# A four-layer graph network on eight cores: every engine's order of work set anew, one GpSimd product moved to ScalarE

### What is the reference?

```python
# layer 1: three-hop diffusion with attention
Xw = h @ Wv + bv; e = leaky_relu(sj[:, None, :] + si[:, :, None] + ab, 0.2)   # sj, si: Xw times the halves of aw
alpha = A * exp(e); transition = alpha / (sum(alpha, -1) + 1e-12)
H = sum_k (transition^k h) @ Wk[k] + bk[k]          # k = 0, 1, 2
x = x + relu(H)
# layer 2: x = x + relu(concat(h, (A h) / max(deg, eps)) @ W.T)
# layer 3: An = dh (A + I) dh, dh = rsqrt(deg + 1);  x = x + relu(An h kernel + bias)
# layer 4: s = (h @ w) @ a; T = exp(leaky(8 tanh((s + s.T) / 8), 0.1)) * A, rows scaled to sum to deg
x = x + T h w
```

### What does the change do?

GpSimd's product `trans` becomes one ScalarE copy with a per-row scale for each graph. The low parts of all seven weight blocks are made by VectorE (`DVE_SPLITS` 3 to 7), none by GpSimd. For pair 0 the step `w10` is split by chunk of the weight, the second chunk being a step `w10c`. The lists of all engines, the banks and the warm-ups are new.

```diff
-DVE_SPLITS = 3
+DVE_SPLITS = 7
 PE_ORDER
-    "w10": [8, 10, 23, 25, 50, 62, 80, 85],
+    "w10": [7, 10, 24, 25, 49, 59, 84, 85],
+    "w10c": [11],
-    "trT": [11, 14, 26, 27, 46, 57, 82, 84],
+    "trT": [13, 15, 26, 28, 54, 60, 86, 88],
 ACT_ORDER
+    "trans": [21, 22, 41, 42, 75, 81, 111, 112],
-    "trt": [21, 23, 40, 41, 64, 76, 101, 102],
+    "trt": [23, 25, 43, 44, 78, 84, 118, 119],
 DVE_ORDER
-    "wlo_d": [14, 19, 20],
+    "wlo_d": [15, 18, 19, 62, 71, 89, 188],
-    "att": [23, 32, 57, 64, 91, 108, 143, 148],
-    "rrow": [29, 34, 63, 65, 93, 112, 144, 161],
+    "att": [29, 31, 64, 68, 107, 113, 164, 165],
+    "rrow": [30, 32, 66, 69, 109, 117, 166, 169],
 POOL_ORDER
-    "trans": [5, 6, 11, 12, 27, 53, 68, 72],
-    "wlo": [17, 21, 39, 71],
-    "am": [9, 18, 24, 25, 26, 70, 76, 77],
+    "am": [5, 9, 14, 15, 30, 43, 60, 69],
...
-WARM_UPS = {('sconst', 0): 4, ('turn0', 0): 8, ('turn0', 1): 4, ('score', 0): 3, ('turn0', 2): 2}
+WARM_UPS = {('sconst', 0): 7, ('turn0', 0): 12, ('turn0', 1): 4, ('score', 0): 4, ('turn0', 2): 2}
...
-            def trans_(p, lo, hi):
-                wait(pool, "rrow0", G * p + hi)
-                wait(pool, "trans_t_ps", G * (p - RING) + hi)
-                pool.tensor_tensor(trans[:, p % RING, lo:hi, :], alpha0[:, p % RING, lo:hi, :], per_row(rrow0[:, p, lo:hi]),
-                                   ALU.mult).then_inc(done["trans"], hi - lo)
...
+            def trans_(p, lo, hi):
+                wait(act, "rrow0", G * p + hi)
+                wait(act, "trans_t_ps", G * (p - RING) + hi)
+                for b in range(lo, hi):
+                    last = act.activation(trans[:, p % RING, b, :], alpha0[:, p % RING, b, :], ACT.Copy,
+                                          scale=rrow0[:, p, b:b + 1])
+                last.then_inc(done["trans"], hi - lo)
...
+            def w10_part(p, lo, hi, chunk):
+                for b in range(lo, hi):
+                    for i, (left, right) in enumerate(((h0t_hi, wts_hi), (h0t_hi, wts_lo), (h0t_lo, wts_hi))):
+                        pe.matmul(of_graph("w10", p, b, 0, 2 * feat), left[:, p % RING, chunk, b, :], right[:, W10 + chunk, :],
+                                  start=(chunk == 0 and i == 0), stop=False, skip_group_check=True)
...
             def w10(p, lo, hi):
 
                 bank_free("w10", p, lo, hi, ("x1", G * p + hi))
-                if p == 0 and lo == 0:
+                wait(pe, "h0t_lo", G * p + hi)
+                if p == 0:
+                    wait(pe, f"wts_lo{W10}", 1)
+                    w10_part(p, lo, hi, 0)
+                    return
```

More of the change, by code:

```diff
@@ L25 @@
 W2, W10, WL1, WGCN, WATT = 0, 1, 3, 5, 6
-DVE_SPLITS = 3
+DVE_SPLITS = 7
 SP_ORDER = {
     "ldsm": [0],
-    "ldx": [(1, 2), 3, 9, 11, 20, 22, 24, 27],
-    "ldw": [4, 7, 8, 16, 17, 18, 19],
+    "ldx": [(1, 2), 3, 9, 10, 11, 19, 20, 27],
+    "ldw": [4, 7, 8, 14, 22, 25, 26],
     "ldwv": [5],
     "ldbk": [6],
-    "ldgb": [10],
-    "ldwa": [12],
-    "lda": [13, 14, 15, 21, 23, 25, 26, 28],
+    "lda": [12, 13, 16, 17, 18, 23, 24, 28],
+    "ldgb": [15],
+    "ldwa": [21],
     "out": [29, 30, 31, 32, 33, 34, 35],
@@ L42 @@
     "sconst": [0],
-    "turn0": [(1, 2), 4, 12, 13, 28, 29, 60, 63],
+    "turn0": [(1, 2), 4, 12, 14, 27, 29, 58, 62],
     "score": [3],
[3 rows of a table removed]
-    "trT": [11, 14, 26, 27, 46, 57, 82, 84],
[L49 to L53, removed]
[3 rows of a table removed]
-    "wgcn": [68, 71, 77, 78, 96, 111, 116, 117],
-    "s4row": [81, 90, 102, 114, 115, 121, 123, (126, 127)],
@@ L59 @@
-    "agg4": [93, 101, 106, 118, 119, 124, 128, (130, 131)],
-    "watt": [109, 110, 120, 122, 125, 129, 132, (133, 134)],
[4 rows of a table added]
+    "trT": [13, 15, 26, 28, 54, 60, 86, 88],
+    "tin": [16, 17, 30, 31, 57, 63, 89, 90],
+    "tout": [18, 21, 32, 35, 61, 68, 91, 92],
+    "amT": [33, 38, 47, 50, 71, 76, 98, 102],
[4 rows of a table added]
+    "wgcn": [66, 67, 72, 80, 101, 112, 116, 117],
+    "late": [78],
+    "s4row": [82, 83, 99, 108, 114, 122, 123, (127, 128)],
+    "agg4": [93, 96, 110, 118, 119, 125, 129, (131, 132)],
+    "watt": [111, 120, 121, 124, 126, 130, 133, (134, 135)],
@@ L61 @@
 }
 ACT_ORDER = {
-    "h0": [(0, 1), 5, 19, 20, 34, 39, 72, 77],
-    "whi": [2, 9, 10, 29, 36, 52, 85],
-    "h0hi": [(3, 4), 8, 22, 24, 42, 43, 78, 81],
+    "h0": [(0, 1), 5, 19, 20, 39, 40, 67, 83],
+    "h0hi": [(2, 3), 7, 24, 28, 45, 46, 82, 90],
+    "whi": [4, 8, 10, 37, 38, 50, 51],
     "uhi": [6],
-    "bhi": [7],
[4 rows of a table removed]
-    "trt": [21, 23, 40, 41, 64, 76, 101, 102],
-    "inner": [25, 26, 44, 45, 73, 84, 108, 111],
-    "amt": [37, 54, 60, 65, 87, 109, 121, 132],
-    "h2": [46, 47, 62, 63, 82, 104, 119, 120],
@@ L77 @@
-    "h2hi": [49, 53, 68, 69, 88, 110, 122, 123],
-    "later": [50],
-    "hwagg": [58, 59, 70, 71, 99, 118, 129, 131],
[4 rows of a table removed]
[L84 to L87, removed]
+    "s0c": [9, 12, 30, 31, 58, 60, 94, 97],
+    "bhi": [11],
[3 rows of a table added]
+    "trans": [21, 22, 41, 42, 75, 81, 111, 112],
+    "trt": [23, 25, 43, 44, 78, 84, 118, 119],
+    "inner": [26, 27, 47, 49, 79, 89, 121, 122],
@@ new lines @@
+    "h2": [48, 52, 61, 64, 92, 117, 127, 128],
+    "h2hi": [53, 55, 70, 71, 99, 120, 129, 136],
+    "amt": [54, 56, 69, 73, 93, 102, 131, 138],
+    "hwagg": [59, 63, 74, 77, 106, 125, 139, 140],
+    "h3": [76, 85, 86, 88, 123, 141, 146, 147],
+    "a3hi": [80, 87, 91, 101, 126, 142, 149, 151],
+    "later": [100],
+    "h4": [104, 105, 124, 137, 145, 155, 157, (165, 166)],
+    "th": [109, 110, 130, 143, 150, 158, 162, (168, 169)],
+    "lth": [113, 114, 132, 144, 153, 159, 163, (170, 172)],
@@ L88 @@
+    "e4": [115, 116, 133, 152, 154, 160, 164, (171, 174)],
+    "a4hi": [134, 135, 148, 156, 161, 167, 173, (175, 176)],
+    "outl": [177],
 }
 DVE_ORDER = {
[5 rows of a table removed]
-    "wlo_d": [14, 19, 20],
-    "ulo": [15],
-    "consts": [16],
-    "blo": [17],
-    "att": [23, 32, 57, 64, 91, 108, 143, 148],
-    "deg": [27, 28, 39, 54, 58, 60, 61, 84],
-    "rrow": [29, 34, 63, 65, 93, 112, 144, 161],
-    "degmax": [36, 40, 45, 59, 79, 81, 110, 111],
-    "rdeg": [38, 48, 76, 80, 88, 138, 149, 170],
[12 rows of a table removed]
-    "gpre": [133, 150, 153, 155, 195, 230, 236, 241],
[10 rows of a table removed]
[4 rows of a table added]
@@ L128 @@
+    "consts": [11],
+    "h0lo": [(13, 14), 17, 36, 40, 74, 75, 135, 136],
+    "wlo_d": [15, 18, 19, 62, 71, 89, 188],
+    "ulo": [16],
+    "blo": [21],
+    "att": [29, 31, 64, 68, 107, 113, 164, 165],
+    "rrow": [30, 32, 66, 69, 109, 117, 166, 169],
+    "deg": [33, 34, 35, 46, 56, 86, 97, 116],
+    "degmax": [38, 44, 48, 57, 93, 94, 106, 177],
+    "rdeg": [41, 49, 51, 77, 98, 111, 115, 193],
[12 rows of a table added]
+    "gpre": [138, 140, 153, 167, 205, 232, 239, 243],
[10 rows of a table added]
 }
 POOL_ORDER = {
-    "rstd0": [(0, 1), 2, 3, 4, 7, 8, 23, 54],
@@ L132 @@
-    "trans": [5, 6, 11, 12, 27, 53, 68, 72],
-    "am": [9, 18, 24, 25, 26, 70, 76, 77],
-    "self": [10, 16, 48, 50, 57, 80, 85, 86],
-    "rstd2": [13, 14, 33, 34, 56, 73, 84, 87],
-    "deg1": [15, 19, 29, 30, 31, 32, 36, 60],
-    "wlo": [17, 21, 39, 71],
[L138 to L142, removed]
[3 rows of a table removed]
[3 rows of a table added]
+    "self": [12, 24, 29, 48, 49, 53, 71, 77],
[4 rows of a table added]
@@ L146 @@
+    "gscale": [27, 40, 41, 47, 59, 81, 86, 88],
+    "resc": [32, 39, 44, 45, 72, 73, 79, 80],
[3 rows of a table added]
 }
 BANK = {
-    "score": [6],
+    "score": [0],
     "sconst": [0],
     "late": [1],
[3 rows of a table removed]
-    "trT": [0, 7, 0, 7, 7, 4, 4, 1],
-    "w10": [(2, 3), (4, 5), (1, 2), (3, 4), (0, 1), (4, 5), (6, 7), (2, 3)],
-    "amT": [0, 4, 4, 2, 3, 0, 7, 7],
[3 rows of a table removed]
[L161 to L164, removed]
-}
@@ L167 @@
-WARM_UPS = {('sconst', 0): 4, ('turn0', 0): 8, ('turn0', 1): 4, ('score', 0): 3, ('turn0', 2): 2}
-WARM_BANK = 4
[3 rows of a table added]
+    "trT": [2, 7, 5, 2, 4, 4, 2, 5],
+    "w10": [(4, 5), (0, 1), (6, 7), (0, 1), (6, 7), (0, 1), (0, 1), (6, 7)],
+    "amT": [5, 5, 3, 1, 0, 4, 2, 7],
[3 rows of a table added]
+    "wgcn": [2, 5, 1, 2, 4, 1, 1, 7],
+    "s4row": [3, 5, 7, 6, 3, 0, 0, (1, 4)],
+    "agg4": [3, 6, 0, 6, 1, 0, 5, (2, 3)],
+    "watt": [(2, 3), (2, 3), (4, 5), (6, 7), (2, 3), (0, 1), (4, 5), (2, 3)],
+}
+WARM_UPS = {('sconst', 0): 7, ('turn0', 0): 12, ('turn0', 1): 4, ('score', 0): 4, ('turn0', 2): 2}
@@ L170, in in_order @@
+WARM_BANK = 7
 def in_order(timetable):
@@ L447, in sc4 @@
                 pool.tensor_tensor(scale4[:, p, lo:hi], rrow4[:, p, lo:hi], deg[:, p, lo:hi], ALU.mult).then_inc(done["scale4"], hi - lo)
-            steps = {"wlo": wlo, "gscale": gscale, "trans": trans_, "deg1": deg1, "dh": dh_, "am": am,
+            steps = {"wlo": wlo, "gscale": gscale, "deg1": deg1, "dh": dh_, "am": am,
                      "self": selfm, "resc": resc, "gt": gt, "al4": al4, "sc4": sc4}
```

(23 more changed lines are left out.)

### What does the profiler show before the change?

The page is one execution under the profiler, slowest core; times in us unless marked ns, Lnnn a source line. Parts: engine busy times, 40 slices in busy tenths (PEclk is TensorE's granted clock), DMA queues, the critical chain, the costliest instruction groups (busy, mean ns, idle before and its releaser), DMA issues. The chain is left out here.

```text
span 158.4 us, 3268 instructions; the slowest of 8 cores (157.1 to 158.4 us)
## 1 busy us (share of the span) xinstructions
PE 147.6 (93%) x908; PEld 131.4 (83%) x908; DVE 113.9 (72%) x429; ACT 93.7 (59%) x216; POOL 66.9 (42%) x131
## 2 busy tenths in 40 slices
PE   7999999999999999999999996999699999949992
PEld 7989889888898888878999985878588998939891
DVE  0347556685994286167576998779789999999793
ACT  3157576496786472476787303956755758367820
POOL 3210060055794864931922506854504271624230
PEclk9999999999999999999999999999999999996998
DMA  4899994000000000000000000000000012002115
GB/s 63 178 271 228 307 240 146 2 0 0 4 2 2 0 0 4 0 0 0 4 2 0 2 0 0 0 4 0 2 0 6 0 66 68 4 0 68 66 66 199
DMA packets 6253, 7.94 MB, mean 50 GB/s; under 512 B 726, under 2 KB 4188, under 8 KB 6236
## 3 DMA queue, kind: packets, MB, share of 16 engines
q1 hardware_dynamic: 6092, 7.62, 17.6%
q10 hardware_dynamic: 144, 0.13, 0.2%
HBM read 5.65 MB, written 2.10 MB: 49 GB/s over the span
## 5 line engine op out<-in xcount | busy, mean ns | idle before, releaser
L391 POOL TENSOR_TENSOR rstd<-var_eps,minus_half 128x2 f32<-128x2 f32 (+1 forms) x34 | 23.2, 684 | 57.2 <-DVE var_eps L640 55.9
L469 ACT ACTIVATE h_of<-xs,shift,rstd 128x256 f32<-128x256 f32 x48 | 26.1, 596 | 13.7 <-DVE shift L645 13.3
L629 DVE BATCH_NORM_STATS2 stats<-xs 128x6 f32<-128x256 f32 x64 | 23.3, 411 | 7.3 <-DMA xs<-in_x 7.3
L810 PE MATMUL banks<-wts_hi,agg_hi 128*128 128x256 f32 x64 | 19.1, 299 | 0.3 <-DVE agg_lo L700 0.3
L810 PE MATMUL banks<-wts_hi,agg_lo 128*128 128x256 f32 x64 | 18.2, 285 | 0.0
L810 PE MATMUL banks<-wts_lo,agg_hi 128*128 128x256 f32 x64 | 18.2, 284 | 0.0
L645 DVE SCALAR_TENSOR_TENSOR shift<-moments,rstd 128x2 f32<-128x2 f32 (+1 forms) x26 | 8.6, 333 | 9.1 <-POOL rstd L391 9.0
L810 PE MATMUL banks<-wts_hi,h0t_hi 128*128 128x512 f32 x32 | 13.4, 418 | 0.0
L810 PE MATMUL banks<-wts_hi,h2t_hi 128*128 128x512 f32 x32 | 13.0, 407 | 0.0
L810 PEld LDWEIGHTS banks<-wts_hi,agg_hi 128*128 128x128 f32 x64 | 12.3, 192 | 0.8 <-issue 0.5
L558 ACT CAST agg_hi<-banks 128x512 fp32r<-128x512 f32 (+1 forms) x17 | 9.3, 557 | 6.3 <-issue 3.7
(11 more groups left out here) (106 smaller groups left out, 400.0 us busy)
## 6 DMA issues: line engine op xcount, KB each, us to landing
xs<-in_x SPq DMA_DIRECT2D x7, 256.0 KB, 7.1
wts<-in_w SPq DMA_DIRECT2D x7, 256.0 KB, 8.0
out<-xs SPq DMA_DIRECT2D x7, 256.0 KB, 2.1
adj_sb<-in_adj SPq DMA_DIRECT2D x8, 128.0 KB, 7.1
xs<-in_x SPq DMA_DIRECT2D x2, 128.0 KB, 3.0
wv_t_sb<-in_wv_t SPq DMA_DIRECT2D x1, 256.0 KB, 7.1
w_att_t_sb<-in_w_att_t SPq DMA_DIRECT2D x1, 256.0 KB, 7.2
gcn_bias_row<-in_b_gcn SPq DMA_DIRECT2D x1, 128.0 KB, 6.8
```

Source lines behind the costliest of these rows:

```text
L391: pool.tensor_tensor(rstd[:, s, p, lo:hi], var_eps[:, s, p, lo:hi], minus_half[:, 0:hi - lo], ALU.pow)\
L469: last = act.activation(h_of[s][:, p % RING, b, :], xs[:, p, b, :], ACT.Relu, bias=shift[:, s, p, b:b + 1], scale=scale[:, p, b:b + 1])
L629: last = dve.bn_stats(stats[:, s, p, b, :], xs[:, p, b, :])
L810: last = pe.matmul(dst, left[:, c, b, :], right(c), start=(first and c == 0 and i == 0), stop=(closes and c == chunks - 1 and i == 2), ski ...
```

### How long did it take before?

| | |
|---|---|
| time, median of 3 | 160.22 us (159.92 to 164.36) |
| the profiled execution | 160.19 us, span 158.4 us |
| TensorE, matmuls | 147.6 us busy (93% of the span) |
| VectorE | 113.9 us (72%) |
| ScalarE | 93.7 us (59%) |
| GpSimd | 66.9 us (42%) |
| TensorE busy in 90 to 100, 110 to 120, 140 to 150 us | 8.55, 8.32, 7.63 us of 10 |
| granted TensorE clock, mean of the 8 cores | 0.985 to 1.000 |
| GpSimd `trans` (L404) x8, mean of one | 667 ns |
| GpSimd `wts_lo` (L386) x4, mean of one | 1315 ns |
| VectorE `wts_lo` (L613) x2, mean of one | 683 ns |
| VectorE `alpha` (L661) x16, mean of one | 366 ns |
| ScalarE on 128x128: `th` from PSUM, `e` (L578) from SBUF, mean of one | 369 ns, 302 ns |

### What happened to the run time?

Faster: a run takes 2.8% less time than it did.

The kernel after takes 155.91 us (155.90 to 156.28) against 160.09 us (159.92 to 164.36) measured beside it: the ratio is 0.972, with an interval of 0.968 to 0.977. It is faster by 4.2 us. The profiled execution took 155.91 us, with a span of 154.2 us.

A forecast was written before the change was run, and what follows sets the result against it. TensorE, busy 147.6 of 158.4 us, was taken to set the time. From 160.2 us, 3.6 us of waits and clock won back and 0.8 us of warm-up delay gave about 157.4 us, 8 times in 10 between 153.8 and 160.9.

The forecast's parts named there:

- TensorE sets the time, and only its waits and its clock can be won: Whole kernel: TensorE busy 147.6 of 158.4 us; about 5.2 us of waits and 1.2 us of lower clock to win.
- VectorE beside wide GpSimd work stands behind the waits: Behind TensorE's three long waits: VectorE slowed beside wide GpSimd work, one alpha 1.37 us against a mean of 0.37.
- The gain comes with taking trans and four weight splits off GpSimd: GpSimd loses 5.3 us of splits and 5.3 us of trans; VectorE gets 2.7 us, ScalarE some 5 us.
- trans no longer queues behind GpSimd's other steps: With trans on ScalarE, it no longer waits in GpSimd's queue; TensorE's wait for GpSimd's trans was 1.4 us.
- the way to the other side: Warm-ups delay first real matmul 3.8 us, ScalarE's list makes new waits: about 163.8 us; slower by over 2% given 0.11.
- 3 to 4 us back: Expected gain on TensorE: half to two thirds of the 6.4 us lost to waits and lower clock.
- The warm-ups cost 0.8 us: Head of the kernel: sixteen more warm-up matmuls cost 1.8 to 3.8 us, partly filling load time, counted as 0.8 us delay.
- A new order makes some waits of its own: The new fixed order adds some waits, so only 3 to 4 of 6.4 us were expected back; no separate size given.

### Why was the prediction right, and what it had wrong?

**The main cause.** In the kernel before, wide GpSimd operations ran beside VectorE just where VectorE had no time to spare; it came late with what TensorE waits for. In the new lists (each engine's fixed order of steps) they no longer cost TensorE time. Four measurements show it. From the first real matmul to the last one the kernel before takes 142.2 us and the kernel after 136.4 us. With GpSimd's wide products cut to 8 columns in the old lists it was 135.9 us, and with the same cut in the new lists 136.0 us. So wide GpSimd work cost 6.3 us in the old lists (5.5 us on the one core that had its full clock in both) and costs 0.4 us in the new ones, and without it the two sets of lists are worth the same. With only the wide operations between 88 and 114 us cut, VectorE was busy for 3.5 us less and first to last matmul took 138.6 us, 3.6 us less, while VectorE's idle time between the alpha at 88 us and the `gcn_sum` that TensorE waits for near 113 us stayed as it was (3.7 and 3.8 us), so it is the blocking and not a sooner GpSimd. (Over the whole kernel, where GpSimd is also sooner done when it is cut, the two were not separated.) The kernel after still holds 3.5 us of such blocking (111.2 us of VectorE against 107.7 us with the cut), and pays 0.4 us for it. With trans and the four weight splits put back on GpSimd, the new lists hold some 5.3 us of it (110.3 us of VectorE against 105.0 us for the same instructions without wide work beside them), and first to last matmul still takes 136.2 us.

Whether the new lists win because wide work left the tight stretch, or because VectorE has more room there, is not separated. Both changed, and in that last kernel two `trans` run between 94 and 97 us and cost nothing.

**How to read it in the trace.** VectorE and GpSimd around 41 us in the kernel before (start, duration):

```profile
41.81 1.34 DVE L645 SCALAR_TENSOR_TENSOR shift<-moments,rstd 128x2 f32<-128x2 f32 x2
...
41.85 1.29 POOL L386 TENSOR_TENSOR wts_lo<-wts,wts_hi 128x512 fp32r<-128x512 f32 x1
```

Two `shift`, of two numbers per partition each, take 1.34 us: the first 0.15 us, the second, which starts just behind the weight split, 1.28 us, until the split is done. An operation that otherwise takes 0.15 us is not working for the rest, it waits inside the operation, and busy time counts it. Groups by form show which operations suffer (busy us, mean ns), first of the kernel before, then of the kernel after:

```profile
L629 DVE BATCH_NORM_STATS2 stats<-xs 128x6 f32<-128x256 f32 x64 | 23.3, 411 | 7.2 <-DMA xs<-in_x 7.0
L645 DVE SCALAR_TENSOR_TENSOR shift<-moments,rstd 128x2 f32<-128x2 f32 x22 | 7.6, 349 | 9.1 <-POOL rstd L391 8.9
```

```profile
L631 DVE BATCH_NORM_STATS2 stats<-xs 128x6 f32<-128x256 f32 x64 | 23.4, 412 | 3.6 <-DMA xs<-in_x 3.5
L647 DVE SCALAR_TENSOR_TENSOR shift<-moments,rstd 128x2 f32<-128x2 f32 x22 | 3.7, 171 | 4.5 <-POOL rstd L391 4.5
```

`stats`, with one input in SBUF, takes 411 and 412 ns; `shift`, with two, falls from 349 to 171 ns. The Trainium skill's page "SBUF — State Buffer" (Who interferes with whom) says that a VectorE instruction with two SBUF inputs contends with a GpSimd instruction that reads SBUF, and that the later one blocks until the first is done. The trace agrees, with these numbers. It also shows a small operation with one input, `var_eps`, stretched to 0.58 us beside a 0.61 us `adj_mean` at 43 us, where 0.16 us is usual; that sentence does not cover it.

GpSimd's timeline shows what the lists did. Before, from 87 to 101 us:

```profile
87.50 0.61 POOL L417 TENSOR_TENSOR adj_mean<-adj_sb,rdeg 128x256 f32<-128x256 f32 x1
88.07 1.42 POOL L386 TENSOR_TENSOR wts_lo<-wts,wts_hi 128x512 fp32r<-128x512 f32 x1
96.50 0.93 POOL L404 TENSOR_TENSOR trans<-alpha,rrow 128x256 f32<-128x256 f32 x1 [7.02 <-DVE var_eps L640]
...
98.69 0.73 POOL L435 TENSOR_TENSOR adj_gcn_t<-adj_mean_t,self_mean 128x256 f32<-128x256 f32 x1
99.39 1.63 POOL L417 TENSOR_TENSOR adj_mean<-adj_sb,rdeg 128x256 f32<-128x256 f32 x2
```

After, from 82 to 101 us:

```profile
82.28 0.62 POOL L417 TENSOR_TENSOR self_mean<-ident,rdeg 128x256 f32<-128x256 f32 x1 [0.17 <-POOL adj_gcn_t L429]
...
91.06 0.69 POOL L391 TENSOR_TENSOR rstd<-var_eps,minus_half 128x2 f32<-128x2 f32 x1 [3.07 <-DVE var_eps L642]
99.32 0.69 POOL L391 TENSOR_TENSOR rstd<-var_eps,minus_half 128x2 f32<-128x2 f32 x1 [7.58 <-DVE var_eps L642]
...
100.29 0.61 POOL L411 TENSOR_TENSOR adj_mean<-adj_sb,rdeg 128x256 f32<-128x256 f32 x1
```

From 83 to 100 us there is now nothing wide on GpSimd. In 90 to 100 us VectorE was 94% busy before and is 72% busy after; part of that is VectorE's own new order, since with the wide operations of 88 to 114 us cut in the old lists it was still 86% busy there. An alpha of that stretch, from VectorE's timeline of the kernel after:

```profile
94.16 0.29 DVE L663 CUSTOM_DVE_ANT_0 alpha<-e,adj_sb 128x128 f32<-128x128 f32 x1 [0.30 <-ACT e L518]
...
96.03 0.15 DVE L670 RECIPROCAL rrow<-row 128x2 f32<-128x2 f32 x1
```

It takes 0.29 us where one beside a weight split had taken 1.37 us.

**Point by point.**

- *TensorE sets the time, and only its waits and its clock can be won.* Right for the greater part. From the first real matmul to the last, the time fell by 5.8 us. About 0.9 us of it hang on the clock, predicted at 1.2: in 140 to 150 us it is 1.00 instead of 0.83, and on the one core that had kept it before, the span was 157.1 us against a median of 158.0 us. (That core had the same 1.9 us wait at 140 us, so the wait alone does not decide about the clock; what does was not followed.) On that core the rest, 4.9 us, is 3.1 us of recorded waits, 0.5 us of gaps too short to be listed, and 1.3 us in which TensorE is less busy with the same 844 matmuls; the cause of these 1.3 us is open.
- *VectorE beside wide GpSimd work stands behind the waits.* Right, for the waits of 1.4 us (for `trans`) and 1.7 us (for `gcn_sum`). The third, 1.9 us for the layer-4 score, has another cause: 1.8 us of it stay with no wide GpSimd work at all. The new lists bring it to 1.5 us.
- *The gain comes with taking trans and four weight splits off GpSimd.* This step failed. With these two moves alone, in the old lists, the kernel took 160.54 us, 1.001 of before (0.997 to 1.004). With them undone in the new lists it took 155.26 us, no slower than with them. The moves take 10.6 us of wide work away, but of the twelve wide operations between 88 and 114 us ten stay. VectorE's busy time between the alpha at 88 us and the `gcn_sum` that TensorE waits for near 113 us falls by 1.2 us, of the 3.5 us that go when all twelve are cut, and 0.9 us of that go into more waiting, above all for ScalarE (1.7 us instead of 0.55 for one normalised h). What makes the gain in their place is the new order: the body's 5.8 us come with or without the moves.
- *trans no longer queues behind GpSimd's other steps.* This failed too. Where TensorE waited 1.4 us for it, GpSimd had stood idle for 7.0 us: `trans` waited for VectorE's reciprocal, which comes thirteen places after the pair's alpha in VectorE's old list, and VectorE was late. Moved to ScalarE in the old lists it did queue: the reciprocal was ready 1.4 us before ScalarE, in order behind another copy, came to it, and TensorE still waited 1.0 us near 97 us. This is the way to the other side that the prediction named, new waits in ScalarE's list, though the new lists avoid it. An earlier place for `trans` in ScalarE's old list was not tried, so some gain from the moves alone is not ruled out.
- *3 to 4 us back.* Too small: the body gave 5.8 us where the sum has 3.6.
- *The warm-ups cost 0.8 us.* Half of what it was. The first real matmul came 1.6 us later, and with the old warm-ups in the new lists the kernel took 154.67 us against 155.91 us. (Two figures beside it are slightly off: six warm-ups in 0.83 us are 0.14 us each, so sixteen cost at least 2.2 us and not 1.8, and 160.2 plus 3.8 is 164.0.) The two errors of size cancel in part, so the sum, 157.4 us, was 1.5 us above the measured 155.91 us. That it came so near is in part luck: its 3.6 us were put down to moves that gave nothing, and the order that gave 5.8 us stands in it only as a small loss.
- *A new order makes some waits of its own.* Right, and small: 0.6, 0.3 and 0.3 us; that the order also makes the gain was missing.

What was not tried: the split of `w10` for pair 0, the banks and each engine's list by itself, the order of the loads among them. So which of the new lists carries the gain is not shown.

### What carries over to other kernels?

A VectorE operation that takes several times the usual time of its form, beside a wide GpSimd operation, is probably blocked and not busy; what it costs depends on where it falls, so look at the stretches where VectorE has no slack and TensorE waits for it, and move the wide work in time before moving it to another engine. To price such contention, cut the suspect operations to a few columns and let their readers read other tiles of the same shape: one run tells about how much is to be won by keeping them apart. An operation moved to another in-order engine queues there; look at what stands in front of it before you expect a gain. Warm-up matmuls ahead of the first real work belong into the gaps only; check that the first real matmul does not come later for them.

### What did the hardware show that was not expected?

Wide GpSimd work made VectorE's busy time 8.9 us longer in the old lists (113.9 us against 105.0 us for the same 429 instructions), 8% of it, and since it is counted as busy time, the list of waits shows none of it. The smallest operations suffer the most in proportion: `shift`, 0.15 us by itself, took 1.28 us beside a weight split.

The price of a blocked microsecond was not expected to differ so much: 3.5 us of blocking between 88 and 114 us in the old lists cost 3.6 us, and the 3.5 us that the new lists still hold cost 0.4 us.
